# A post-norm decoder layer in 16 tiles: attention operands packed per head, mask as two products, paired denominators, layer norms on VectorE, and a written-out instruction order

### Which function is being tuned?

```python
q, k, v = heads(x @ wq.T), heads(x @ wk.T), heads(x @ wv.T)      # (16, 128, 16 heads, 16)
q, k = apply_rope(q), apply_rope(k)
weights = softmax(einsum("bshd,bstd->bsht", q, k) / sqrt(16))    # 16 x 16 per position
x = layernorm(x + (weights @ v) @ wo.T)

# WKV recurrence over the 128 positions, per channel; k = x, v = ctx
y[t] = (past_num[t] + exp(u + k[t]) * v[t]) / (past_den[t] + exp(u + k[t]))
x = layernorm(x + y)

# feed-forward, 256 -> 704 -> 256, int8-like activations, ternary weights
h = silu(bitlinear(x, w1)) * bitlinear(x, w2)
x = layernorm(x + bitlinear(h, w3))
```

### What was edited?

q, k and v: the columns of the weights are reordered so that k and v of one head stand side by side in 32 columns of the PSUM bank. One block transpose on VectorE reads that bank directly and replaces the two of k and v and the copy on ScalarE. The mask is no longer part of q and k; two products per tile, of 4 rows by 512 columns, put it into the score banks first. The products with v run once over all 128 rows, with v laid out block-diagonally (16 products per tile in place of 32). The high part of the row maximum is a bfloat16 view of the float32 value and not an operation of its own.

WKV: the denominators of positions n and n+64 are multiplied, the reciprocal is taken of the 128 products, and GpSimd forms the cross terms and multiplies. exp(u + k) is made from the other exponential by two scaled copies on ScalarE.

Layer norms: VectorE adds epsilon and does the scaling; GpSimd keeps the power. The attention's division moves from VectorE to GpSimd, the last rounding of h from GpSimd to ScalarE, and the absolute sums of the weights from VectorE to ScalarE.

Buffers and order: x, its transposed copy, the context and the small columns have storage for every tile, most other intermediates are doubled, and all loads are issued without waiting for a buffer. The step loop is gone: each engine's order is written out call by call, stages of several tiles mixed in an order that differs from period to period. VectorE's order puts the scaling of the first output norm right after the attention norm of the last tile; on TensorE the last tile's attention output stands between the two halves of the first feed-forward products of tile 12.

```diff
+            def mask_scores(k):
...
-                for first_quad in (0, 2):
-                    for g in range(first_quad, first_quad + 2):
-                        if first_quad == 2:
-
-                            wait(pe, scored[g - 2], k.t + 1)
-                    for b in range(8):
-                        for g in range(first_quad, first_quad + 2):
-                            half = b % 2
-                            col = (g // 2) * 256 + (b // 2) * BLK
-                            rows = slice(PAD * g, PAD * g + MASK_ROWS)
-                            q = qkD[k.slot][rows, 0, b * BLK:(b + 1) * BLK]
-                            kk = qkD[k.slot][rows, 1, b * BLK:(b + 1) * BLK]
-                            last = mm(ps_s[64 * half:64 * half + 64, g % 2, col:col + BLK], kk, q,
-                                      start=(g < 2 and b < 2), stop=False, skip_group_check=True)
-                            if g < 2 and b == 7:
-                                last.then_inc(scored[g], 1)
-                last.then_inc(scores, 1)
+                for bank in range(2):
+                    rows = slice(PAD * bank, PAD * bank + BT)
+                    mm(ps_s[:, bank, :], mask[rows, 0:P], mask[rows, P:P + 512], start=True, stop=False,
+                       skip_group_check=True)
+
+            def score(k, part):
+                if part == 0:
+                    pe.wait_ge(q_turned, k.t + 1)
+                    pe.wait_ge(kv_turned, k.t + 1)
+                else:
+
+                    pe.wait_ge(scored[0], k.t + 1)
+                    pe.wait_ge(scored[1], k.t + 1)
+                for b in range(8):
+                    for g in (2 * part, 2 * part + 1):
+                        half = b % 2
+                        col = part * 256 + (b // 2) * BLK
+                        rows = slice(PAD * g, PAD * g + HD)
+                        last = mm(ps_s[64 * half:64 * half + 64, g % 2, col:col + BLK],
+                                  kvD[k.slot][rows, b * BLK:(b + 1) * BLK], qD[k.slot][rows, b * BLK:(b + 1) * BLK],
+                                  start=False, stop=False, skip_group_check=True)
+                        if part == 0 and b == 7:
+                            last.then_inc(scored[g], 1)
+                if part == 1:
+                    last.then_inc(scores, 1)
 
...
+            def weigh_v(k):
+                if k.t == 0:
+                    pe.wait_ge(dve_consts, 8)
+                wait(pe, res_done[0], k.t)
+                pe.wait_ge(v_blocks, 2 * (k.t + 1))
+                for bank in range(2):
+                    pe.wait_ge(exped[bank], k.t + 1)
                 for jj in range(4):
-                    for g in range(QUADS):
-                        src = (g // 2) * 256 + jj * BLK
-                        dst = (2 * jj + half) * BLK
-                        last = mm(ps_o[PAD * g:PAD * g + PAD, dst:dst + BLK],
-                                  v_blk[k.slot][rows, jj, g, :], probs[rows, g % 2, src:src + BLK],
-                                  start=True, stop=True)
-                last.then_inc(weighed if half == 0 else heads_out, 1)
+                    for low in range(2):
+                        for high in range(2):
+                            src = high * 256 + jj * BLK
+                            dst = low * 256 + jj * BLK
+                            last = mm(ps_o[64 * high:64 * high + 64, dst:dst + BLK],
+                                      v_blk[k.slot][:, jj, 2 * high + low, :],
+                                      probs[k.slot][:, low, src:src + BLK], start=True, stop=True)
+                last.then_inc(heads_out, 1)
 
...
+            def copy_v(k):
+                if k.t == 0:
+                    act.wait_ge(consts, N_CONST)
+                act.wait_ge(v_turned, k.t + 1)
                 wait(act, heads_out, k.t - 1)
-                fn(v_blk[k.slot][:].rearrange("p j g d -> p (j g d)"), ps_kv, ACT.Copy).then_inc(v_blocks, 1)
+                turned = ps_qkv[:].rearrange("p (j g d) -> p j g d", g=QUADS, d=PAD)
+                for half in range(2):
+                    rows = slice(64 * half, 64 * half + 64)
+                    fn(v_blk[k.slot][rows, :, :, PAD * half:PAD * half + HD], turned[rows, :, :, HD:PAD],
+                       ACT.Copy).then_inc(v_blocks, 1)
...
+            def now_from_past(k):
+
+                if k.t == 0:
+                    act.wait_ge(u_gains, 1)
+                act.wait_ge(ctx_past, k.t + 1)
+                for h in range(HALVES):
+                    last = fn(now[k.slot][:, :, h, :], past[k.slot][:, :, h, 1:TP1], ACT.Copy, scale=u_gain[:, h:h + 1])
+                last.then_inc(now_ready, 1)
...
-            def layernorm(k, i):
-
-                wait(act, nmr_done[i], k.t + 1)
-                if i == 0:
-                    dst = x1[k.slot]
...
-                fn(dst[:], res[i][:], ACT.Identity, bias=nmr[i][:], scale=rstd[i][:]).then_inc(ln_done[i], 1)
-
...
+            def abs_sums(i):
+                raw, dst = weight_pairs[i]
+                act.wait_ge(*ld_ffn[i])
+                fn(dst, raw, ACT.Abs, accum_out=wsum[:, i:i + 1]).then_inc(w_sums, 1)
+
...
+            def whole_h(k):
+                act.wait_ge(h_scaled, k.t + 1)
+                wait(act, hq_turned, k.t - 1)
+                fn(hq16[k.slot][:, 0:HIDDEN], hq32[k.slot][:], ACT.Identity, bias=-MAGIC).then_inc(h_whole, 1)
 
...
+            def pair_den(k):
+
+                pool.wait_ge(frac_done, k.t + 1)
+                g.tensor_tensor(den_pair[k.slot][:], frac[k.slot][:, 0, :, 0:HT], frac[k.slot][:, 0, :, HT:P],
+                                ALU.mult).then_inc(den_paired, 1)
+
+            def cross_terms(k):
+                pool.wait_ge(frac_done, k.t + 1)
+                for a in range(2):
+                    last = g.tensor_tensor(cross[k.slot][:, :, a, :], frac[k.slot][:, 1, :, a * HT:(a + 1) * HT],
+                                           frac[k.slot][:, 0, :, (1 - a) * HT:(2 - a) * HT], ALU.mult)
+                last.then_inc(crossed, 1)
 
             def divide(k):
-                wait(pool, frac_done, k.t + 1)
-                wait(pool, den_recips, k.t + 1)
-                wait(pool, y_turned, k.t)
-                g.tensor_tensor(yT[:], frac[:, 1], den_rec[:], ALU.mult).then_inc(y_ready, 1)
+                pool.wait_ge(crossed, k.t + 1)
+                pool.wait_ge(den_recips, k.t + 1)
+                wait(pool, y_turned, k.t - 1)
+                g.tensor_tensor(yT[k.slot][:].rearrange("p h (a n) -> p h a n", a=2), cross[k.slot][:],
+                                den_rec[k.slot][:].unsqueeze(2).broadcast_to([P, HALVES, 2, HT]), ALU.mult
+                                ).then_inc(y_ready, 1)
 
             def inv_std(k, i):
-                wait(pool, mv_done[i], k.t + 1)
-                g.tensor_tensor(var_eps[i][:], mv[i][:, 1:2], eps[:], ALU.add).then_inc(eps_added[i], 1)
-                wait(pool, eps_added[i], k.t + 1)
-                wait(pool, ln_done[i], k.t)
-                g.tensor_tensor(rstd[i][:], var_eps[i][:], minus_half[:], ALU.pow).then_inc(rstd_done[i], 1)
-                wait(pool, rstd_done[i], k.t + 1)
-                g.tensor_scalar(nmr[i][:], mv[i][:, 0:1], rstd[i][:], -1.0, ALU.mult, ALU.mult
-                                ).then_inc(nmr_done[i], 1)
+                if k.t == 0 and i == 0:
+                    pool.wait_ge(consts, N_CONST)
+                pool.wait_ge(eps_added[i], k.t + 1)
+                g.tensor_tensor(rstd[i][:, k.t:k.t + 1], var_eps[i][:, k.t:k.t + 1], minus_half[:], ALU.pow
+                                ).then_inc(rstd_done[i], 1)
+
+            def normalise(k):
+                pool.wait_ge(o_recips, k.t + 1)
+                wait(pool, attn_turned, k.t - 1)
+                g.tensor_tensor(attn[k.slot][:].rearrange("p (h d) -> p h d", d=HD), o_tok[k.slot][:, :, 0:HD],
+                                o_rec[k.slot][:].unsqueeze(2).broadcast_to([P, HEADS, HD]), ALU.mult
+                                ).then_inc(attn_ready, 1)
...
+            def kv_to_dmajor(k):
+                dve.wait_ge(kv_projected, k.t + 1)
                 wait(dve, scores, k.t - 1)
-                v.transpose(channel_major(qkD[k.slot][:, 1]), qkv_tok[:, 1]).then_inc(k_dmajor, 1)
-
-            def turn_v(k):
-                wait(dve, kv_copied, k.t + 1)
-                wait(dve, v_blocked, k.t)
-                v.transpose(channel_major(vT[:]), qkv_tok[:, 2]).then_inc(v_turned, 1)
+                v.transpose(channel_major(kvD[k.slot][:]), ps_qkv[:].rearrange("p (h d) -> p h d", d=PAD)
+                            ).then_inc(kv_turned, 1)
...
-            def max_hi_part(k):
-                wait(dve, maxed, k.t + 1)
-                wait(dve, shifted, 2 * k.t)
-                v.tensor_copy(max_hi[:], row_max[:]).then_inc(hi_ready, 1)
-
-            def max_lo_part(k):
-                wait(dve, hi_ready, k.t + 1)
```

(234 more changed lines are left out.)

1893 lines of the change are left out of this document (1455 added, 438 removed).

### Where does the old version spend its time?

The page is one execution under the profiler, slowest core; times in us unless marked ns, Lnnn a source line. Parts: engine busy times, 40 slices in busy tenths (PEclk is TensorE's granted clock), DMA queues, the critical chain, the costliest instruction groups (busy, mean ns, idle before and its releaser), DMA issues.

```text
span 260.4 us, 9989 instructions
## 1 busy us (share of the span) xinstructions
PE 208.2 (80%) x3778; PEld 139.9 (54%) x3778; DVE 217.7 (84%) x544; ACT 160.9 (62%) x329; POOL 161.5 (62%) x336
## 2 busy tenths in 40 slices
PE   1759699989899999999999999999997795625611
PEld 0235457657666666666666666766665662413310
DVE  2534987999999999999999999999999977686331
ACT  2212175446686877777777787777777665655631
POOL 0100007647866869696968778787777787876541
PEclk9986869999999999999999999999999757555665
DMA  6920002102020020212201120203020201000001
GB/s 194 369 66 23 3 1 65 58 7 64 4 64 3 3 83 23 65 29 58 61 26 43 44 71 17 84 3 83 5 63 3 63 3 40 10 13 21 0 20 42
DMA packets 11968, 12.34 MB, mean 47 GB/s; under 512 B 1872, under 2 KB 11152, under 8 KB 11920
## 3 DMA queue, kind: packets, MB, share of 16 engines
q1 hardware_dynamic: 11200, 11.67, 14.5%
q10 hardware_dynamic: 720, 0.03, 0.2%
HBM read 9.60 MB, written 2.10 MB: 45 GB/s over the span
## 4 chain that ended last, share of the span: by engine, by line
PE 50%; DVE 22%; issue 18%; ACT 4%; POOL 3%; DMA 1%; DVEq 1%; POOLq 0%; ACTq 0%
PE ps_qkv L393 13%; PE ps_s L429 9%; PE ps_o L476 5%; PE ps_w L379 4%; DVE amax_h L972 4%; PE ps_c L528 4%; DVE vT L863 3%; PE ps_a L514 3%; DVE qkD L858 3%; PE ps_b L514 3%; DVE gate L965 2%; DVE den_rec L941 2%; PE ps_o L379 2%; DVE wsum L1009 2%; PE ps_o L462 2%
## 5 line engine op out<-in xcount | busy, mean ns | idle before, releaser
L393 PE MATMUL ps_qkv<-wqkv,xT 128*128 128x512 f32 x64 | 35.5, 683 | 1.9 <-DVE qkv_tok L842 1.9
L733 POOL TENSOR_TENSOR var_eps<-mv,eps 128x1 f32<-128x1 f32 x48 | 9.2, 192 | 39.8 <-DVE mv L925 39.3
L745 POOL TENSOR_TENSOR hid<-gate,up_s 128x352 f32<-128x352 f32 x32 | 29.8, 932 | 2.1 <-ACT up_s L628 1.8
L736 POOL TENSOR_TENSOR rstd<-var_eps,minus_half 128x1 f32<-128x1 f32 x48 | 26.4, 551 | 3.8
L941 DVE RECIPROCAL den_rec<-frac 128x256 f32<-128x256 f32 x16 | 27.7, 1733 | 0.0
L429 PE MATMUL ps_s<-qkD 20*64 20x64 f32 x1024 | 23.9, 234 | 3.3 <-PE ps_s L429 3.3
L462 PE MATMUL ps_o<-probs,v_blk 64*32 64x64 f32 x1024 | 21.7, 225 | 4.6 <-DVE res L908 3.6
L577 ACT ACTIVATE qkv_tok<-ps_qkv 128x512 f32<-128x512 f32 x16 | 9.6, 598 | 25.3 <-PE ps_qkv L393 25.3
L387 PE MATMUL ps_qkv<-wqkv,xT 128*128 128x256 f32 x64 | 19.8, 431 | 6.1 <-DMA wqkv<-wqkv_in 5.3
L429 PEld LDWEIGHTS ps_s<-qkD 20*64 20x64 f32 x1024 | 19.8, 143 | 8.1 <-PE ps_s L429 5.1
L660 ACT ACTIVATE hqT<-ps_c 128x768 bf16<-128x768 bf16 x16 | 13.0, 811 | 16.4 <-PE ps_c L521 16.4
(11 more groups left out here) (110 smaller groups left out, 569.5 us busy)
## 6 DMA issues: line engine op xcount, KB each, us to landing
xT<-xT_in SPq DMA_DIRECT2D x16, 128.0 KB, 2.4
x_res<-x_in SPq DMA_DIRECT2D x16, 128.0 KB, 2.7
ctxT<-ctxT_in SPq DMA_DIRECT2D x16, 128.0 KB, 2.4
out<-y_out SPq DMA_DIRECT2D x16, 128.0 KB, 1.7
w_raw<-w_in SPq DMA_DIRECT2D x2, 704.0 KB, 6.7
wqkv<-wqkv_in SPq DMA_DIRECT2D x2, 384.0 KB, 4.2
w_raw<-w_in SPq DMA_DIRECT2D x1, 640.0 KB, 8.6
wo<-wo_in SPq DMA_DIRECT2D x1, 256.0 KB, 4.9
```

What stands on the lines that cost most here:

```text
L393: last = mm(ps_kv, xT[k.slot][:, h, :], wqkv[:, h, C:3 * C], start=h == 0, stop=h == 1)
L736: g.tensor_tensor(rstd[i][:], var_eps[i][:], minus_half[:], ALU.pow).then_inc(rstd_done[i], 1)
L745: g.tensor_tensor(hid[:, half * FH:(half + 1) * FH], gate[half][:], up_s[half][:], ALU.mult).then_inc(hid_done[half], 1)
```

### What were the times without the change?

| quantity | value |
| --- | --- |
| time, median of 3 runs | 261.02 us (260.56 to 261.51) |
| profiled execution, span | 260.4 us |
| TensorE busy | 208.2 us (80%) |
| VectorE busy | 217.7 us (84%) |
| ScalarE busy | 160.9 us (62%) |
| GpSimd busy | 161.5 us (62%) |
| VectorE idle, 0 to 20 us | 20.00 - 7.43 = 12.57 us |
| VectorE idle, 200 to 261 us | 61.00 - 36.98 = 24.02 us |
| one-column VectorE operation (128x1, c_x, c_h, s_h) | 0.15 to 0.20 us |
| one block transpose of 128x512, k | 0.66 us |
| absolute sums of the weights, VectorE (wsum, 3 operations) | 4.8 us |
| GpSimd: var_eps and nmr of one layer norm | 0.19 and 0.29 us |

### Faster or slower?

New time over old: 0.948, so faster.

The changed kernel takes 248.12 us (median of 4 runs, 247.02 to 248.44) against 261.26 us before: ratio 0.948, 95% interval 0.944 to 0.952. That is faster by 13 us, but slower than the forecast of 232 us and outside its range of 221 to 246 us. The profiled execution has a span of 246.0 us.

A forecast was written before the change was run, and what follows sets the result against it. The prediction took VectorE to set the pace, with TensorE level after the change. From 261 us it took 11 us for the tiles, 3 for the fill and 15 for the drain: 232 us, range 221 to 246 us.

The forecast's parts named there:

- What bounds the kernel: Steady part: VectorE sets the pace, 12.3 us per tile before; after the change TensorE is level, about 11.35 against 11.4 us.
- What VectorE loses: VectorE, per tile: transpose of v 0.69, division 0.475, high part of the maximum 0.24, half the reciprocal 0.8; 2.2 us less.
- What a scaling costs: VectorE, three layer-norm scalings of 256 columns per tile: 0.25 us each by the clipping of the weights, 0.75 us together.
- 11.6 us per tile: Steady part: neither VectorE nor TensorE quite full, 11.6 us per tile; sixteen tiles at 0.7 us less give 11 us.
- TensorE's share: TensorE, per tile: loses half of the v products, about 0.65 us, gains two mask products, about 0.4 us; about 11.35 us.
- The fill: Start of the kernel: the weight sums leave VectorE, up to 4.8 us, of which 3 us counted as saved.
- The drain: From 200 us on: written-out order fills VectorE's 24 us of idle time with feed-forward work and postponed norms; 15 us saved.
- The other side: Whole kernel: engines wait for each other in turn, 13 us per tile, drain unchanged, 271 us; chance of slower 0.05.

### Why was the prediction right in direction and wrong in size?

**Main cause.** By the recorded durations, the change takes about 40 us of work off VectorE, the engine that sets the pace, and puts 37 us back, 30.6 us of it in 48 layer-norm scalings of 0.647 us each. I had estimated 0.25 us for one. VectorE is busy as long as before (218.0 against 217.7 us), and the 13 us that the kernel gained are idle time that VectorE had after 200 us (23.4 us before, 6.9 us now). With each scaling cut to 0.24 us (it rewrites 16 of 256 columns, so the layer norm is left out) and nothing else altered, VectorE was busy 198.2 us and the kernel took 234.8 us in place of 248.1 us. The scalings' price is worth 13.3 us of the 16 us that were missing. That this lands 2.8 us from the forecast of 232 us is in part luck: VectorE's busy time fell by 19.5 us against the kernel before, where the forecast had counted 11 + 3 = 14 us, and its idle time by 8.7 us (from 42.7 to 34.0), where it had counted 15 us.

**What bounds the kernel: right.** I took VectorE as the engine that sets the pace. It was busy 29.93 of 30 us in the middle before, and it is after (19.90 of 20 us between 100 and 120 us). I had also called TensorE level with it after the change. TensorE was close (19.52 of 20 us there), but with 6.7 us of its products left out, and nothing else altered, the kernel still took 247.6 us.

**What VectorE loses: right.** I forecast 2.2 us per tile. The reciprocal fell by 0.80 us, and the transpose of v, the division and the high part of the maximum are gone; together this is 35.2 / 16 = 2.2 us by the recorded durations. One of the rows was inflated: the division took 0.417 us in the median and once 1.374 us, while GpSimd rounded the weights, and I subtracted its mean of 0.475 us. That was a sign, in the kernel before, of what the scalings would meet. The epsilon additions, forecast at 0.5 us for three, take 3 x 0.142 = 0.43 us by their records.

**What a scaling costs: the step that failed.** I put a layer-norm scaling of 256 columns at 0.25 us, by columns from the clipping of the weights, an operation of the same kind with constants as operands; it measured 0.647 us. (The clipping's 0.895 us is the mean of pieces of 1408, 1408 and 1536 columns, 1451 and not 1,390; that changes little.) Two things were missing. First, the operation is larger: the median scaling takes 0.414 us, which is (0.414 - 0.25) x 48 = 8 us. A scaling reads its mean and inverse deviation from columns. A one-column operation takes 0.142 us with constants and 0.197 us with one such operand, and a tensor_scalar that fills 256 columns with a constant as operand took 0.281 us in the kernel before; so the operands look like most of the difference, which no run tried by itself. Second, it waits for GpSimd, which I had only checked for being less busy: the mean is 0.233 us above the median, 11 us in all. Each of the 22 scalings above 0.43 us ended 0.145 to 0.152 us after a GpSimd operation. With each scaling also writing an accumulator column that nobody reads, a form that showed no such waits, none was longer than 0.540 us and the kernel took 244.7 us, though the operation itself is slower (0.530 us and a read of 0.08 us). The Trainium skill, SBUF - State Buffer, section Who interferes with whom, says that a tensor_scalar in its two-port mode and a GpSimd operation exclude each other, and that the form with an accumulator is exempt. Beside GpSimd's operations on 256 or more columns the trace agrees (up to 1.455 us against at most 0.540 us); beside its one-column power it does not, as a scaling that started under one took 0.41 us. The scan met GpSimd too: it took 1.233 us in the mean and 1.290 us at most before the change, and 1.406 us in the mean and 2.373 us at most after.

**11.6 us per tile: nearly met, without the saving behind it.** I took 0.7 us per tile, 11 us in all, as saved. The first and the last scan start at 37.4 and 213.6 us, 11.7 us apart per tile, against 47.2 and 229.5 us, 12.2 us, before. But that period comes with work that was put off: from the start of the last scan VectorE still has 25.9 us of work, where it had 14.9 us before. Summed over the kernel VectorE's work did not fall, and the 11 us did not come. With the short scalings the period was 11.0 us. I also took ScalarE and GpSimd as losing about 1 us per tile each: they lost 0.97 and 0.42 us.

**TensorE's share: wrong, with little effect.** I forecast 0.65 us per tile off the products with v. They went from 21.7 to 19.3 us in all, 0.15 us per tile: half as many products of twice the rows and columns of weights. The mask products cost 6.2 / 16 = 0.39 us, as forecast.

**The fill: wrong, small.** I counted 3 us for the weight sums leaving VectorE. The sums did leave, but VectorE's idle time in the first 60 us went only from 18.6 to 17.9 us; the 4.8 us are part of the 40 us above, which the scalings used up.

**The drain: right in size.** I counted 15 us of VectorE's 24 us of idle time after 200 us as saved. VectorE idles 6.9 us after 200 us in place of 23.4 us, 16.5 us less. As VectorE's total work is unchanged, the measured gain of 13 us is this idle time, less 2.6 us more of it between 60 and 200 us. I had put it down to the written-out order. No run separates the order from the doubled buffers and the early loads, which came with it, so their shares stay open. The attention of the first and the last tile also starts earlier: the maxima of the scores run from 14.6 to 187.1 us, and ran from 20.5 to 202.5 us.

**The other side.** My case for a slower kernel was an order in which engines wait for each other, 13 us per tile and 271 us (16 x 0.7 us added to 261 us is 272 us). It did not come about in the changed kernel. Such waits can be had, though: the same operations in a step loop took 297.5 us at 14.3 us per tile, with VectorE idle for a tenth of the steady part (how much of it is my placing of the new calls is open). And the scalings moved back to ScalarE, 25.6 us less on VectorE, took 250.3 us: ScalarE and GpSimd gained 23.6 and 13.6 us of work, and VectorE waited 13.2 us for the normed tiles.

### What carries over to other kernels?

When work is moved to the engine that sets the pace, price it by a row with the same kinds of operands, and ask what the neighbour engine runs at that time: here a VectorE scaling with input and output in SBUF, the on-chip memory, cost its own 0.41 us or had to wait for a GpSimd operation, up to 1.46 us. Whether the neighbour is the less busy engine says nothing about that. Look at the longest beside the mean and the median. To find what a term is worth, cut that term to the price that was estimated for it and leave every hand-over in place; moving it to another engine changes too much at once and pointed the wrong way here.

### What did the runs show of the hardware?

- Some pairs of operations of VectorE and GpSimd exclude each other. A scaling that starts 0.06 us behind a GpSimd product ends 0.15 us after it. A scan over two operands, 1.23 us alone, took up to 2.37 us. GpSimd's one-column power, 0.550 us, took up to 1.47 us when it started under a scan, and ended 0.34 us after it. The Trainium skill, SBUF - State Buffer, section Who interferes with whom, names two inputs from SBUF, beside a GpSimd operation that reads SBUF, as a condition for this; the scan has two.
- Others do not: the layer norm's statistics, 48 passes of VectorE over 256 columns, took at most 0.428 us whatever GpSimd did, and the residual additions, which read one input from PSUM, at most 0.484 us. A scaling that started 0.07 us into a power took 0.41 us.
- A tensor_scalar of 256 columns with two column operands takes 0.414 us, and 0.530 us plus a read of 0.08 us when it also writes an accumulator; with the slower form VectorE was busy 3.5 us less and the kernel was 3.4 us faster.
